# Graph attention: next slot's logits at the head of TensorE's slot, both maxima ahead of VectorE's leaky step

## The diff under test

Two orders are changed; every instruction stays. On TensorE, slot w now begins with the logits of head w + 1, slot 7 with those of head 0 of the next graph (`at(4)`); before, slot w did its own logits behind `turn(w)`. On VectorE both maxima of a slot now come ahead of the leaky step of the head before, with the first two weighings between and behind them, and the third weighing follows the leaky step directly.

```diff
@@ VectorE
                         maxima(w, 0)
-                        weigh(g, n)
-                        if g and w:
-                            leak(w - 1)
                         if w == 5 and g0:
                             dve.wait_ge(stats, count(g0, 4, TILES))
                             dve.wait_ge(scale, count(g0, 4, back=2))
+                        weigh(g, n)
+                        maxima(w, 1)
+                        if w == 5 and (h := g0):
+                            for t in range(TILES):
+                                dve.bn_aggr(mv[par(h)][:, t, :], st[par(h)][:, t, :]).then_inc(stats, 1)
                         weigh(g, n + 1)
+                        if g and w:
+                            leak(w - 1)
+                        if n + 2 < end:
+                            weigh(g, n + 2)
@@
-                        maxima(w, 1)
-                        if w == 5 and (h := g0):
-                            for t in range(TILES):
-                                dve.bn_aggr(mv[par(h)][:, t, :], st[par(h)][:, t, :]).then_inc(stats, 1)
-                        if n + 2 < end:
-                            weigh(g, n + 2)
@@ TensorE
-                    g5, g6, g7 = at(5), at(6), at(7)
-
-                    def logits(h):
-                        if g := g5:
+                    g4, g5, g6, g7 = at(4), at(5), at(6), at(7)
+
+                    def logits(g, h):
+
+                        if g:
                             if h == 0:
                                 pe.wait_ge(headed[par(g)], pairs(g, 16 * HEAD_MOVES))
@@
                     for w in range(8):
+                        logits(*((g5, w + 1) if w < 7 else (g4, 0)))
                         turn(w)
-                        logits(w)
                         if w:
                             attend(w - 1)
```

## The program it belongs to

```python
feat_proj = (feats @ fc_w + fc_b).reshape(bs, n, HEADS, dim).transpose(0, 2, 1, 3)
q = feat_proj @ q_w + q_b
k = feat_proj @ k_w + k_b
logits = q + jnp.swapaxes(k, -1, -2)
masked = logits + (1.0 - adj_mat[:, None]) * NEG
masked = jax.nn.leaky_relu(masked, negative_slope=0.01)
attn = jax.nn.softmax(masked, axis=-1)
out = attn @ feat_proj
out = out.transpose(0, 2, 1, 3).reshape(bs, n, HEADS * dim)
out = out @ fp_w + fp_b + feats
return jax.nn.sigmoid(out)
```

## Baseline

| what | value |
|---|---|
| time, median of 3 | 1678.18 us (1673.67 to 1678.63) |
| the profiled execution | 1679.94 us; span 1678.2 us |
| whole span: TensorE, VectorE, ScalarE busy | 1383.1, 1124.8, 968.4 us |
| stretch 900 to 1000 us (graph attention): TensorE, VectorE, ScalarE busy | 86.80, 83.73, 78.30 us |
| granted TensorE clock in that stretch | 1.00 |
| first reciprocal of slot 0, three rounds in a row | at 903.38, 923.50, 943.43 us |

### One profiled run, no edit

The page is one execution under the profiler, slowest core; times in us unless marked ns, Lnnn a source line. Parts: engine busy times, 40 slices in busy tenths (PEclk is TensorE's granted clock), DMA queues, the critical chain, the costliest instruction groups (busy, mean ns, idle before and its releaser), DMA issues. The chain is left out here.

```text
span 1678.2 us, 40438 instructions
## 1 busy us (share of the span) xinstructions
PE 1383.1 (82%) x9480; PEld 1193.4 (71%) x9481; DVE 1124.8 (67%) x4563; ACT 968.4 (58%) x2389; POOL 572.6 (34%) x925
## 2 busy tenths in 40 slices
PE   2999979998478888888888888877888599999950
PEld 1777779998257676767666777767777489999950
DVE  3999856665478888888888888755666444444425
ACT  1666646664268877777777777733434234444433
POOL 3787621111211111111111100037777545555540
PEclk9999989999589999999999999988999799999985
DMA  7222210000100000000000000051111222222239
GB/s 214 92 97 87 63 30 1 0 0 1 42 15 15 15 15 15 14 15 14 15 14 15 20 15 9 2 148 46 41 43 39 62 65 71 72 69 71 71 85 250
DMA packets 94612, 82.52 MB, mean 49 GB/s; under 512 B 11062, under 2 KB 79030, under 8 KB 94390
## 3 DMA queue, kind: packets, MB, share of 16 engines
q1 hardware_dynamic: 75302, 57.71, 12.4%
q0 software_dynamic: 8704, 17.91, 3.4%
q10 hardware_dynamic: 10512, 5.90, 1.4%
HBM read 56.50 MB, written 24.20 MB: 48 GB/s over the span
## 5 line engine op out<-in xcount | busy, mean ns | idle before, releaser
L880 PE MATMUL c_po<-c_V,c_ET 128*128 128x129 f32 x2048 | 280.7, 280 | 86.0 <-DVE c_z L685 83.7
L880 PEld LDWEIGHTS c_po<-c_V,c_ET 128*128 128x128 f32 x2048 | 250.2, 192 | 109.3 <-DVE c_z L685 67.8
L787 ACT ACTIVATE c_E<-c_L,c_shift 128x256 f32<-128x256 f32 x512 | 234.1, 511 | 1.4 <-DVE c_shift L740 1.4
L774 ACT COPY c_ET<-c_pe 128x512 f32<-128x512 f32 x256 | 149.4, 584 | 146.5 <-PE c_pe L103 145.3
L652 DVE CUSTOM_DVE_ANT_0 c_L<-c_pk,c_mask 128x256 f32<-128x256 f32 x512 | 208.6, 410 | 13.7 <-PE c_pk L838 13.7
L1503 ACT ACTIVATE e_hT<-e_ph,e_b 128x256 f32<-128x256 f32 x288 | 120.7, 471 | 165.9 <-PE e_ph L1533 164.4
L659 DVE SCALAR_TENSOR_TENSOR c_L<-c_L 128x512 f32<-128x512 f32 x256 | 175.3, 685 | 9.4 <-PE c_pk L838 4.9
L749 POOL TENSOR_TENSOR c_ve<-c_mv,lneps 128x2 f32<-128x2 f32 x32 | 16.3, 510 | 477.4 <-DVE c_mv L731 477.4
L1485 POOL DMA_INDIRECT rows_out<-e_y,e_to x144 | 140.4, 975 | 57.3 <-issue 56.9
L685 DVE SCALAR_TENSOR_TENSOR c_z<-c_po,c_inv,c_z 128x128 f32<-128x128 f32 x448 | 155.4, 347 | 2.2
L103 PEld LDWEIGHTS c_pe<-ident,c_E 128*128 128x128 f32 x1024 | 124.1, 142 | 45.8 <-issue 41.5
(11 more groups left out here) (220 smaller groups left out, 2652.3 us busy)
## 6 DMA issues: line engine op xcount, KB each, us to landing
e_xg<-rows_in SPq DMA_DIRECT2D x72, 129.0 KB
a_AT<-in_adjT SPq DMA_DIRECT2D x32, 256.0 KB, 2.7
WC<-in_WrT SPq DMA_DIRECT2D x32, 256.0 KB, 2.8
c_AN<-in_adj SPq DMA_DIRECT2D x32, 256.0 KB, 2.6
f_y<-rows_out SPq DMA_DIRECT2D x16, 512.0 KB, 6.4
X<-in_x SPq DMA_DIRECT2D x8, 512.0 KB, 7.4
c_head_keys<-c_qkT SPq DMA_DIRECT2D x256, 1.5 KB
out<-X ACTq DMA_DIRECT2D x8, 512.0 KB, 4.2
```

The source lines that it names most:

```text
L774: act.copy(ET[w % 2][:, :], p_e[w % 2][:, :]).then_inc(e_sb, 1)
L787: act.activation(E[par(g)][:, t, h, :], L[par(g)][:, t, h, :], ACT.Exp, bias=shift[par(g)][:, n:n + 1]).then_inc(exped, 1)
L880: mm = nc.tensor.matmul(p_o[i % 2][:, c:c + D + 1], ET[w % 2][:, (2 * k + m) * P:(2 * k + m + 1) * P], V[par(g)][:, m, n % HEADS, :], star ...
```

## A guess before measuring

Neither engine was taken as full: VectorE and TensorE wait for each other. 1.7 us per pair times 15 pairs, 25 us, less 5 us at loop returns, gave 20 us, rounded to 18: 1660 us, range 1645 to 1679.

## On the chip

Slower: a run takes 1.2% more time than it did.

| | before | after |
|---|---|---|
| time, median of 4 | 1675.93 us (1673.56 to 1678.63) | 1695.65 us (1694.23 to 1697.12) |
| ratio | | 1.0115 (95% interval 1.0102 to 1.0128) |
| span of the profiled execution | 1678.2 us | 1694.4 us |
| 500 to 1100 us: TensorE, VectorE, ScalarE busy | 516.54, 497.84, 466.04 us | 516.05, 489.44, 442.61 us |
| granted TensorE clock there | 1.00 | 0.92 |

A forecast was written before the change was run, and what follows sets the result against it.

The forecast's parts named there:

- The logits waits go.: Attention stage: the change removes VectorE's waits for logits, 75.3 us in 108 waits; no arithmetic goes or comes.
- The stall exists and costs about 4 us.: TensorE, slot 7 of every second round: head 0's logits wait about 4 us for the next graph's keys.
- The delayed round takes 20.5 us, so a pair of rounds is still 1.7 us shorter than before.: Attention rounds: the delayed round loses 0.4 us (20.1 before), the other gains 2.1; 15 pairs give 25 us.
- 1.8 us from the landing to the next round, through logits, turn and attend(6).: End of the delayed round: once the keys land, logits, turn, attend(6) and latency take 1.8 us.
- The keys are written 10.1 us into the round.: Delayed round: the writing of the next graph's keys comes 10.1 us in, a term of the round's 20.5 us.
- the forecast's 8.6 us to the landing: Delayed round: from the keys' writing until their DMAs have landed, about 8.6 us.
- The other round takes 17.7 us.: Round that nothing else delays: 16.8 us of VectorE work, ScalarE close behind; 17.7 us, 2.1 under the ordinary 19.8.
- Loop returns of 2.8 us become visible, 1.2 us more each.: Four loop returns: VectorE idles 2.8 us, of which 1.2 used to be a wait anyway and becomes extra; 5 us lost.
- The strongest way to the other side: Attention rounds: keys land 1.5 us later, ScalarE holds other rounds at 19 us; a pair costs 1 us more, kernel 1695 us.

## Looking back

### Why the prediction was wrong

The main cause of the measured outcome: the change puts the logits of the next graph's head 0 ahead of turn(7) and attend(6) in TensorE's order, and in every second round their keys have not landed then. TensorE stands for 5.1 us, work that was ready waits behind it, and TensorE's granted clock falls from 1.00 to 0.50. With this one head's logits put back behind turn(0), and the rest of the change kept, the kernel took 1644.30 us in place of 1695.65; with seven of the eleven moves of the keys left out and the whole new order kept, it took 1597.49 us. With TensorE given matmuls to do in the stall, so that its clock stayed at 1.00, it took 1673.00 us.

The prediction named this stall, and sized it too small. It is judged point by point:

- **The logits waits go.** Right: VectorE's 75.3 us in 108 waits before are 0.2 us in one wait after.
- **The stall exists and costs about 4 us.** Right in place, 5.08 us in size.
- **The delayed round takes 20.5 us, so a pair of rounds is still 1.7 us shorter than before.** This is the step that failed. The delayed round takes 23.4 to 23.9 us, and a pair of rounds about 41.2 us in place of the 38.2 that were forecast. These 3 us in each of 14 pairs are about 42 us; the rounds in which the pipeline fills and drains, which the forecast left as they were, came out 4.5 and 2.1 us shorter, and what remains is about the gap between 1660 and 1695.65 us. In the round from 918.42 to 941.83 us the parts of the 23.41 us are: the writing of the keys has ended 10.76 us into the round (10.1 forecast), the keys land 8.95 us after that (8.6 forecast), and the next round starts 3.70 us later (1.8 forecast).
- **1.8 us from the landing to the next round, through logits, turn and attend(6).** The largest error, 1.9 us, and of two parts. First, attend(6) is not the last thing that VectorE needs: it also waits for the last two exponentials of ScalarE's slot 7, and ScalarE makes them after its copy of turn(7)'s blocks, so they too had been put behind the stall. With TensorE kept busy during the stall and its clock at full speed, the interval was still 3.07 us, so this part is 1.3 us. With turn(7) ahead of the stall instead, and the clock low, it was 2.37 us and ended with attend(6). The wait can be read from the kernel before: VectorE's slot 0 has a wait for `exped` of two graphs back ahead of all else, and the prediction followed only the wait for `attended`. Second, 0.6 us are the clock.
- **The clock.** The prediction left it out: it stood at 1.00 in this stage, and no stall then was longer than 1.6 us. In the 5 us stall it falls to 0.50, and stays there until 5 us after the work has begun again. Five filler matmuls in the stall, with the keys waited for as long as before (5.16 us from the fillers' start to the logits), kept it at 1.00 and brought 1673.00 us: the fall of the clock alone costs about 23 us of the kernel. Without this part the change would have been a draw (ratio 0.9975), not the gain of 1% that was forecast. The Trainium skill, page "TensorE: Matmul & The Clock Gate", section "HAM oscillation — how this bites in real kernels", describes this pattern, a wait for data in every step that throttles the engine each time, and the trace agrees. The page counts the loss as the slow time times one half; from 936 to 943.5 us the mean clock is 0.54, so by that it would be 3.4 us for a pair, an estimate. The filler matmuls gave back 1.8 us (a pair took 39.4 us in place of 41.2). Of the rest, about 0.8 us fell before 938.13 us, when nothing ran; the remainder was presumably hidden behind other waits, which no run shows directly.
- **The keys are written 10.1 us into the round.** In the kernel before this is where the writing starts (913.47 - 903.38 us), but the forecast's 8.6 us to the landing fit the writing's end, the 913.95 us that it names; so it seems that the 0.48 us of the writing itself fell out of the sum. The start moved too, by 0.2 us in the round from 918.42 us (10.29) and by 0.6 us in every other writing round (10.78), since the second maximum of slot 4 now stands ahead of it. With VectorE's new order alone it was 10.69 us, and the kernel took 1681.21 us (ratio 1.0033).
- **The other round takes 17.7 us.** It took 17.7 to 17.9 us, but by luck: 1.2 us of that are the low clock behind the stall, which the forecast did not have. With the filler matmuls keeping the clock up it was 16.6 us, and with seven of the eleven moves left out 16.8.
- **Loop returns of 2.8 us become visible, 1.2 us more each.** Right, 1.1 us measured: a round with a return was 1.2 us longer than its like before and is 2.3 us longer after.
- **The strongest way to the other side, 1695 us by keys 1.5 us later and by ScalarE, which holds the other rounds at 19 us.** The time was met, not the way: the keys landed 1.0 us later in all, and the other rounds took 17.7 to 17.9 us.

That TensorE's early logits are worth something is shown too: with VectorE's new order alone the kernel took 1681.21 us, and with the logits of heads 1 to 7 early besides, 1644.30 us. That most of the stall can be spared by putting the wait later is also shown, but only for a place behind all of the round's own work (behind turn(0) of the next round): one step later, behind turn(7), the kernel still took 1692.68 us, with attend(6) and attend(7) still behind the wait and at the low clock: the delayed round became 1.0 to 1.3 us shorter and the next one 1.1 us longer. What stays open: TensorE's new order without VectorE's wasn't tried, nor a place right behind attend(6) or attend(7).

### What to carry to other kernels

Hoisting an instruction on an engine that works in order hoists its waits too: for the one item that crosses to the next unit of work, look when its data land (here 8.95 us after they are written, with eleven moves issued 0.69 us apart), and put it behind everything that is ready by then. When sizing a stall, list every wait at the head of the engine that it delays, and follow each of them through the other engines, not only the one that bound before. And look at what the clock does in a stall: here TensorE stood 5.1 us in every second round, and the fall of its clock turned a draw into a loss of 1.15%.

### What the runs showed of the hardware

- With TensorE idle from 933.05 us the granted clock was still 1.00 in 935 to 936 and fell within 936 to 937; after the restart at 938.13 it rose again within 943 to 944. In the kernel with the logits behind turn(7) it was alike: idle from 928.70, still 1.00 in 931 to 932, fallen within 932 to 933, at work again at 933.34, risen within 939 to 940. TensorE's waits of up to 1.6 us in the kernel before left it at 1.00.
- Small moves within SBUF took the same time to issue though their sizes differ: eight of 1.5 KB took 5.52 us, three of 4 KB 2.03 us, 0.69 and 0.68 us each. The last landed at most 1.24 us after the end of its issue (936.89 to 938.13).
- At each of the four returns of the hardware loop VectorE was idle ahead of its first reciprocal for 2.76 to 3.03 us, in all seven kernels alike.
